# Reordered front, steps and end, and products grouped by kind, in a fused attention and feed-forward block

**Profiler page.** One profiled execution on the slowest core, in us unless ns is written; L12 is line 12 of the kernel. 1 busy time (PEld: TensorE's weight loads), 2 busy tenths in 40 slices (PEclk: granted clock), 3 DMA queues, 4 the chain that ended last, 5 costly groups with the idle time before them and its releaser, 6 DMA issues.

```text
span 66.7 us, 1526 instructions
## 1 busy us (share of the span) xinstructions
PE 60.0 (90%) x555; PEld 41.8 (63%) x555; DVE 40.1 (60%) x101; ACT 33.3 (50%) x74; POOL 29.1 (44%) x48
## 2 busy tenths in 40 slices
PE   0999999999998999599999999999899999996900
PEld 0998598575755746347647666766656556885800
DVE  2200355894967776359896949929839904085470
ACT  5200449203459664454960754693836683906620
POOL 4907989101988999997300079404000003000400
PEclk9999999999999999999999999999999999999999
DMA  0876000000000000000000000000002000200031
GB/s 0 189 168 196 2 0 0 0 0 1 11 1 1 1 1 1 1 1 15 1 1 1 1 1 10 6 1 1 1 0 80 1 10 0 79 0 0 0 111 46
DMA packets 3262, 1.57 MB, mean 23 GB/s; under 512 B 1336, under 2 KB 3256, under 8 KB 3256
## 3 DMA queue, kind: packets, MB, share of 16 engines
q1 hardware_dynamic: 2528, 1.48, 7.8%
q10 hardware_dynamic: 696, 0.00, 0.5%
q0 software_dynamic: 32, 0.00, 0.0%
HBM read 0.92 MB, written 0.52 MB: 22 GB/s over the span
## 4 chain that ended last, share of the span: by engine, by line
PE 64%; issue 11%; DVE 11%; ACT 7%; POOL 2%; POOLq 1%; DVEq 0%
PE M L599 17%; PE E L609 8%; PE OB L623 7%; PE M L536 7%; PE XA L559 5%; DVE mx L417 4%; ACT ex L300 3%; PE XA L550 2%; PE XB L649 2%; PE XB L657 2%; PE XB L653 2%; PE XA L574 2%; PE XB L550 1%; PE XB L658 1%; PE E L671 1%
## 5 line engine op out<-in xcount | busy, mean ns | idle before, releaser
L417 DVE TENSOR_REDUCE mx<-M 128x2 f32<-128x512 f32 x32 | 20.7, 681 | 7.1 <-PE M L599 7.1
L300 ACT ACTIVATE ex<-E 128x512 f32<-128x512 f32 x28 | 15.2, 594 | 11.1 <-PE E L609 11.0
L599 PE MATMUL M<-K,Q 32*128 32x256 f32 x128 | 19.3, 403 | 0.0
L609 PE MATMUL E<-Q,K 32*128 32x256 f32 x120 | 18.9, 400 | 0.0
L599 PEld LDWEIGHTS M<-K,Q 32*128 32x128 f32 x128 | 12.3, 191 | 5.2 <-issue 3.6
L609 PEld LDWEIGHTS E<-Q,K 32*128 32x128 f32 x120 | 12.0, 184 | 1.2 <-issue 0.7
L204 POOL TENSOR_SCALAR pick<-qidx_f 128x128 f32<-128x128 f32 x16 | 10.3, 646 | 1.2
L225 POOL TENSOR_TENSOR res<-yr,x 128x256 f32<-128x256 f32 x3 | 2.2, 727 | 18.1 <-DVE yr L460 18.1
L210 POOL TENSOR_SCALAR K<-kq,keep,kb 128x256 f32<-128x256 f32 x6 | 3.3, 558 | 11.0 <-ACT kq L275 10.9
L623 PE MATMUL OB<-ex,vp 128*32 128x256 f32 x96 | 6.4, 385 | 0.0
L536 PE MATMUL M<-ident 128*128 128x128 f32 x22 | 4.7, 396 | 1.5 <-POOL ident L192 1.5
(11 more groups left out here) (145 smaller groups left out, 86.4 us busy)
## 6 DMA issues: line engine op xcount, KB each, us to landing
xs<-in_x_dram SPq DMA_DIRECT2D x4, 128.0 KB, 2.4
Q<-mxt SPq DMA_DIRECT2D x32, 1.0 KB
out_dram<-res SPq DMA_DIRECT2D x3, 128.0 KB, 1.7
wqkv_n<-in_L_conv_Wqkv_dram SPq DMA_DIRECT2D x1, 192.0 KB, 3.0
out_dram<-res SPq DMA_DIRECT2D x2, 64.0 KB, 1.5
qidx_i<-in_L_ffn_qidx_dram SPq DMA_DIRECT2D x1, 64.0 KB, 2.6
wproj_n<-in_L_conv_Wproj_dram SPq DMA_DIRECT2D x1, 64.0 KB, 2.4
wffn_n<-in_L_ffn_W_dram SPq DMA_DIRECT2D x1, 64.0 KB, 2.3
```

Of the source, the lines that this page charges most:

```text
L300: act.activation(ex[:, w % NE, :, :].rearrange("p t q -> p (t q)"), E[:, w % NX, :], ACT.Exp, scale=float(D) ** -0.5).then_inc(ex_ok, 1)
L417: dve.tensor_reduce(mx[:, u % 2, :, i], M[:, n % NM, :].rearrange("p (t k) -> p t k", t=NT), AX_X, ALU.max, negate=True).then_inc(max_ok, 1)
L599: last = pe.matmul(M[:, (n + k) % NM, t * T:(t + 1) * T], Q2[r, b, e, t::2], K1[r, b, e, :], start=True, stop=True)
L609: last = pe.matmul(bank[:, t * T:(t + 1) * T], K1[r, bv, ev, t * P:(t + 1) * P], Q2[r, bv, ev, :], start=True, stop=True)
```

**Old kernel.**

| | before |
|---|---|
| time, median of 3 runs | 68.66 us (68.34 to 68.75) |
| the profiled execution: its time | 68.79 us |
| the profiled execution: its span | 66.7 us |
| TensorE matmul busy | 60.0 us (90%), 555 instructions |
| TensorE weight load busy | 41.8 us (63%) |
| VectorE busy | 40.1 us (60%) |
| ScalarE busy | 33.3 us (50%) |
| GpSimd busy | 29.1 us (44%) |
| loads of x: issue to landing, median | 2.4 us |
| granted TensorE clock | 1.00 |

**Computes.**

```python
x = x + _L0_conv_ref(_ln_c(x), gamma, beta, Wqkv, bqkv, Wproj, bproj)
t = _to_tokens(x)
t = t + _L0_ffn_ref(_ln_t(t), qidx, scales, W)
x = _from_tokens(t, x)

# _ln_c, _ln_t: layer norm over the 128 channels
# _L0_conv_ref: a second layer norm with gamma and beta, then 8 heads of size 16:
t = t @ Wqkv.T + bqkv
Q, K, V = jnp.split(t.reshape(B, hw, 8, 48).transpose(0, 2, 1, 3), 3, axis=-1)
A = jax.nn.softmax(jnp.einsum('bhqd,bhkd->bhqk', Q, K) / scale, axis=-1)
O = jnp.einsum('bhqk,bhkd->bhqd', A, V)      # then @ Wproj.T + bproj
# _L0_ffn_ref
w_lora = (NF4_TABLE[qidx].reshape(-1, 16) * scales[:, None]).reshape(qidx.shape)
out = (x @ w_lora.T) @ W.T
```

**Modification.** In the front, the first load is issued in two halves from two queues, the warming transposes go from 18 to 8 and the four later ones go. In the steps, the tables move the norms, projections and values of later images to earlier steps, VectorE turns the attention output back ahead of the maxima, and ScalarE instead of VectorE copies the turned weights. Within a step the four products for the maxima are now issued first and the four for the exponentials behind them; before, they alternated in pairs. In the end, products and VectorE's additions are reordered. The fourth maximum takes another bank, and some banks are exchanged.

```diff
-        CENTRE = {2: 2, 6: 3}
-        VARIANCE = {3: 2, 8: 3}
-        KQ = {1: 1, 4: 2, 10: 3}
-        VALUES = {2: 1, 6: 2, 12: 3}
-        WX, BPV, W2, JOIN = 0, 1, 9, 14
+        CENTRE = {1: 2, 4: 3}
+        VARIANCE = {2: 2, 6: 3}
+        KQ = {2: 1, 4: 2, 8: 3}
+        VALUES = {3: 1, 6: 2, 10: 3}
+        WX, BPV, W2, JOIN = 0, 8, 9, 14
         OUT = {10: 0, 14: 1}
         FFN = {12: 0}
         HQ = T // 2
-        bank_xc = lambda b: XB if b in (1, 2) else XA
+        bank_xc = lambda b: XB if b else XA
...
-        last_bank = (XB[:, :, :].rearrange("p a q -> p (a q)"), E[:, 0, :])
-        last_x1 = (last_bank[0][:, HQ:2 * HQ], E[:, 1, 0:HQ])
-        last_y = (last_bank[0][:, 3 * HQ:4 * HQ], E[:, 1, HQ:2 * HQ])
+        last_bank = (XB[:, :, :].rearrange("p a q -> p (a q)"), M[:, 0, :])
+        last_x1 = (last_bank[0][:, HQ:2 * HQ], M[:, 1, 0:HQ])
+        last_y = (last_bank[0][:, 3 * HQ:4 * HQ], M[:, 1, HQ:2 * HQ])
+
+        def max_bank(n):
+
+            return E[:, 1, :] if n == 3 else M[:, (n if n < 3 else n - 1) % NM, :]
+
+        def exp_bank(w):
+
+            return M[:, w % 2, :] if w in (2 * NU - 4, 2 * NU - 3) else E[:, w % NX, :]
...
-            sp.dma_start(xs[:, 0, :], x_v[0]).then_inc(x_in[0], 16)
+            sp.dma_start(xs[:, 0, 0:HQ], x_v[0][:, 0:HQ]).then_inc(x_in[0], 16)
...
+            act.dma_start(xs[:, 0, HQ:T], x_v[0][:, HQ:T]).then_inc(x_in[0], 16)
...
-            keep_v(0, M[:, 2, 0:T])
-
-            def half_exponentials(w, h, bank):
+            keep_v(0, E[:, 0, 0:T])
+            act.wait_ge(pe_wx, 1)
+            act.activation(wx_t[:, :, :].rearrange("c a o -> c (a o)"), XB[:, 0, :], ACT.Copy).then_inc(wx_ok, 1)
...
                     scaled(FFN[s - 1])
                 if s + 2 in OUT:
                     block_turn(OUT[s + 2])
+                if s + 1 in OUT:
+                    turn_back(OUT[s + 1])
                 maximum(2 * s)
...
-            def last_sum(h):
+            def last_x(h):
                 dve.wait_ge(pe_x1y, h + 1)
-                if h == 0:
-
-                    dve.wait_ge(ln2_ok, L + 1)
-                    dve.wait_ge(res_ok, 2)
                 dve.tensor_tensor(half(x1, h), last_x1[h], xb[:, h * HQ:(h + 1) * HQ], ALU.add).then_inc(x1_ok, 1)
+
+            def last_scaled(h):
                 dve.wait_ge(r2_ok, L + 1 + h)
                 dve.tensor_tensor(half(yr, h), last_y[h], half(r2, h), ALU.mult).then_inc(yr_ok, 1)
+
+            def last_sum(h):
...
+            dve.wait_ge(res_ok, 2)
+            dve.wait_ge(ln2_ok, L + 1)
+            last_x(0)
+            last_scaled(0)
+            last_x(1)
+            last_scaled(1)
+            last_sum(1)
             last_sum(0)
-            last_sum(1)
 
...
-                    if u == 1:
-                        pe.wait_ge(v_ok, 1)
                 if v is not None:
                     bv, ev = divmod(v // 2, 2)
                     w = 2 * v
+                    if v == 0:
+                        pe.wait_ge(v_ok, 1)
+                        pe.wait_ge(max_ok, 4)
                     pe.wait_ge(m_in[v % 2], 32 * (v // 2 + 1))
-                for t in range(NT):
-                    if u is not None:
+                if u is not None:
+                    for t in range(NT):
                         for k, i in enumerate(row_groups(u)):
                             r = slice(32 * i, 32 * i + 32)
-                            if t == 0 and n + k >= NM:
-                                pe.wait_ge(max_ok, n + k + 1 - NM)
-                            last = pe.matmul(M[:, (n + k) % NM, t * T:(t + 1) * T], Q2[r, b, e, t::2],
+                            if t == 0 and n + k >= 4:
+                                pe.wait_ge(max_ok, n + k - NM + (1 if n + k >= 7 else 0))
+                            last = pe.matmul(max_bank(n + k)[:, t * T:(t + 1) * T], Q2[r, b, e, t::2],
                                              K1[r, b, e, :], start=True, stop=True)
                             if t == NT - 1:
                                 last.then_inc(pe_max, 1)
-                    if v is not None:
+                if v is not None:
+                    for t in range(NT):
                         for k, i in enumerate(row_groups(v)):
                             r = slice(32 * i, 32 * i + 32)
-                            if t == 0 and NX <= w < 2 * NU - 2:
-                                pe.wait_ge(ex_ok, w + k + 1 - NX)
-                            bank = E[:, (w + k) % NX, :] if w < 2 * NU - 2 else M[:, k, :]
-                            last = pe.matmul(bank[:, t * T:(t + 1) * T], K1[r, bv, ev, t * P:(t + 1) * P],
+                            if t == 0 and w >= NX:
+                                if v == NU - 2:
+                                    pe.wait_ge(max_ok, 2 * NU)
+                                else:
+                                    pe.wait_ge(ex_ok, w + k + 1 - (2 * NX if v == NU - 1 else NX))
+                            last = pe.matmul(exp_bank(w + k)[:, t * T:(t + 1) * T], K1[r, bv, ev, t * P:(t + 1) * P],
                                              Q2[r, bv, ev, :], start=True, stop=True)
                             if t == NT - 1:
                                 last.then_inc(pe_s, 1)
...
-            keep_warm(18, M[:, 0, 0:P])
+            keep_warm(8, M[:, 0, 0:P])
...
-            keep_warm(4, M[:, 0, 0:P])
             pe.wait_ge(xn_ok, 1)
             project(OB[:, 0, :], 0, 1).then_inc(pe_k, 1)
             project(XA[:, 0, :], 0, 0).then_inc(pe_q, 1)
+            values(0, E[:, 0, 0:T])
             variance(1)
-            values(0, M[:, 2, 0:T])
...
+                if s in CENTRE:
+                    centre(CENTRE[s])
+                if s in VALUES:
+                    values(VALUES[s], XA[:, :, :].rearrange("p a q -> p (a q)"))
                 if s in OUT:
                     centre2(OUT[s])
                 if s in FFN:
                     feed_forward(FFN[s])
-                if s in VALUES:
-                    values(VALUES[s], XA[:, :, :].rearrange("p a q -> p (a q)"))
-                if s in CENTRE:
-                    centre(CENTRE[s])
                 if s in VARIANCE:
                     variance(VARIANCE[s])
 
-            scores(NU)
-            feed_forward(1)
-            scores(NU + 1)
-            project_out(2)
-            scores(NU + 2)
-            attend_half(6, 0, OB)
-            centre2(2)
-            attend_half(6, 1, XA)
-            attend_half(7, 0, OB)
-            attend_half(7, 1, XA)
-            feed_forward(2)
-
 
             def half(h):
                 return slice(h * HQ, (h + 1) * HQ)
 
             def fixed_part(h):
                 pe.matmul(last_bank[h][:, 0:HQ], cmat[:, :], xb[:, half(h)], start=True, stop=False)
+                if h:
+                    pe.matmul(last_y[h], w2c_t[:, :], xb[:, half(h)], start=True, stop=False)
 
             def centred(h):
                 pe.wait_ge(ot_ok, L + 1 + h)
                 pe.matmul(last_bank[h][:, 0:HQ], wj_t[:, 0, :], ot[:, 1, half(h)], start=False, stop=True).then_inc(pe_xc2, 1)
 
             def sums(h):
-                pe.matmul(last_x1[h], wproj_t, ot[:, 1, half(h)], start=True, stop=True)
-                pe.matmul(last_y[h], w2c_t[:, :], xb[:, half(h)], start=True, stop=False)
-                pe.matmul(last_y[h], wj_t[:, 1, :], ot[:, 1, half(h)], start=False, stop=True).then_inc(pe_x1y, 1)
+                if h == 0:
+                    pe.matmul(last_y[h], w2c_t[:, :], xb[:, half(h)], start=True, stop=False)
+                pe.matmul(last_y[h], wj_t[:, 1, :], ot[:, 1, half(h)], start=False, stop=True)
+                pe.matmul(last_x1[h], wproj_t, ot[:, 1, half(h)], start=True, stop=True).then_inc(pe_x1y, 1)
 
             def last_variance(h):
                 pe.wait_ge(sq2_ok, L + 1 + h)
                 pe.matmul(last_bank[h][:, T:T + HQ], jmat[:, :], sq2[:, 1, half(h)], start=True, stop=True).then_inc(pe_y, 1)
 
+            scores(NU)
+            scores(NU + 1)
+            feed_forward(1)
+            scores(NU + 2)
+            project_out(2)
+            attend_half(6, 0, OB)
+            attend_half(6, 1, XA)
+            attend_half(7, 0, OB)
             pe.wait_ge(xb_ok, 1)
             pe.wait_ge(yr_ok, 2)
+            centre2(2)
+            attend_half(7, 1, XA)
             fixed_part(0)
+            centred(0)
             fixed_part(1)
-            centred(0)
+            feed_forward(2)
             centred(1)
             pe.wait_ge(sq2_ok, L + 1)
             sums(0)
```

More of the change, by code:

```diff
@@ L182, in _ @@
                 store(b)
-            for h in range(2):
-                sp.wait_ge(last_ok, h + 1)
+            for h in (1, 0):
+                sp.wait_ge(last_ok, 2 - h)
                 sp.dma_start(out_v[L][:, h * HQ:(h + 1) * HQ], res[:, L, h * HQ:(h + 1) * HQ]).then_inc(stored, 16)
@@ L225, in add_back, with add_picks @@
```

(52 more changed lines are left out.)

**Predicted.** TensorE, busy for 60.0 of 66.7 us, was taken as the bound. The terms -1.7 -1.2 +0.6 -0.3 = -2.6 us led from 68.66 to about 66.1, stated as 66.3 us, 8 times in 10 between 64.4 and 69.4.

**Effect.** Change in run time: -5.0%.

The changed kernel is faster: the ratio of its time to that of the kernel before is 0.9499, 95% interval 0.941 to 0.9588. The median of four executions is 65.92 us (64.99 to 72.33) against 68.5 us (68.08 to 68.75). The other two took 64.99 and 65.06 us, which by the ratio is 3.4 us less than before.

A forecast was written before the change was run, and what follows sets the result against it.

The forecast's parts named there:

- The front: Start of the kernel: eight warming transposes instead of eighteen free TensorE earlier, winning 1.7 of the possible 2.0 us.
- a slower clock in the front: At the start, fewer warming products slow the clock, which would only take back part of the 1.7 us.
- The steps: Within the steps, turning the attention output back ahead of the maxima, with earlier projections: 1.2 us less waiting.
- The order of the products within a step: Grouping maxima and exponential products by kind in 13 steps: 0.1 us a step, 1.3 us, half hidden, +0.6 us.
- The feared case: In 13 steps, row groups start in order: 0.43 us each, +5.6 us, about 71.0 us; slower by over 1% 0.16.
- The end: End of the kernel: both halves' additions regrouped and the last fixed product moved ahead, -0.3 us.

**Why the prediction was near in the sum and wrong in three of its terms.**

The main cause of the faster kernel, worth about half of the gain, is the shorter front: the first useful product no longer stands behind 18 warming transposes. It starts at 3.27 instead of 5.41 us, and the first score product 1.74 us earlier. TensorE does not stand still less over the whole: outside its matmuls the span has 6.8 us, against 6.7 before, while its busy time fell by 3.8 us, of which the warming transposes are 2.7 (4.10 and 0.60 against 1.97). By the traces the span shrank by 3.7 us: 1.74 in the front, 1.07 in the steps, 0.89 from step 15 to the end. The prediction said 66.3 us; the median was 65.92, and the ratio to the kernel before, 0.9499, stands for about 65.1. That the forecast lies so near the median is luck: by the ratio it is 1.2 us too high.

The front was forecast at -1.7 us, because 18 warming transposes kept TensorE busy until 5.4 us while the first image was there at about 3.3, and because the bias loads would hold the chain before the whole 2 us were won. The first half is so, and the size came out: the first score product came 1.74 us earlier. The second half is so, but more by the loads' issue than by their landing. Of the 2.14 us by which the first product starts earlier, 0.32 were lost because ScalarE was still issuing the three bias loads until 4.64 us and took the squares only then, and 0.17 because the bias addition waited for the last of them, landed at 6.81, and the normalisation stood behind it. The issue ended 0.5 us later than before because the half load of x had been put ahead of it. The whole load, issued at 0.73, landed 2.5 us later, the half ones at about 3.0; by these numbers, an estimate, splitting the load could win at most 0.2 us at the first product and cost more behind it. No run took the split back alone.

With the new start of the front alone in the old kernel the time fell by 2.2% (0.9778, 0.9696 to 0.9859), 1.5 us. With only the number of transposes put back to 18 in the changed kernel it rose by 1.1 us, to 66.16 us, and the first score product came 0.82 us later. So the front is the largest single part. About half of it by the trace is the ten transposes; the other 0.92 us belong to the four later ones, the split load and the moved products together, and were not divided further. A size read from one execution also varies: with the products in pairs again and the same front, the first score product started at 9.68 us and not 9.50.

The prediction also held that a slower clock in the front would only take back part of the 1.7 us. In the one trace with a fall, of the old kernel with the new front, the mean granted clock was 0.58 from 12 to 20 us and that execution took 70.56 us, 3.6 us above the median of its kernel. Whether the fewer warming products bring it about is not shown.

The steps were forecast at -1.2 us, mostly by turning the attention output back ahead of the maxima. The size was near, -1.07 us, but by luck, for this step of the prediction was wrong: it took 1.29 us of VectorE's work on the chain of waits as time that could be won. TensorE was busy with the score products of the next step until 46.87 us in the old trace, and the projection that needed the turned output started at 46.94, so 0.07 us was all that the wait was worth. After the change the stretch from the start of that step's score products to the projection took 1.47 us (42.66 to 44.13) instead of 1.55 (45.39 to 46.94). What the steps did win lies elsewhere: 0.88 us between the steps 6 and 8, where the old kernel let TensorE stand for 0.68 us until ScalarE had copied image 2's values out of the bank that image 3's centring was to overwrite. The prediction counted on the earlier projections too, but on no wait for a bank. The new tables put that centring into an earlier step and another bank. That is read from the two traces, and no run changed the bank alone. The rest is a balance of work moved between steps: 0.33 us more in steps 8 to 11, 0.49 less in steps 12 to 14.

The order of the products within a step was forecast to cost 0.6 us, as a compromise between nothing and one pass of 0.21 us in each of 13 steps. It cost nothing that the times show. With the products in pairs again and all else as in the changed kernel, the time was 65.08 us, the ratio 0.9489 against 0.9499, and the span 63.0 us in both. In the trace the exponential products start 0.03 us behind the maxima products although the program has all four maxima products ahead of them, and a full step takes 1.16 us against 1.15. At most some 0.2 us over fifteen steps are left open by the two traces. The feared case, two passes lost a step and 71.0 us, rested on row groups that wait for each other in program order, and here they did not.

The end was forecast at -0.3 us, by regrouped additions on VectorE and a product moved ahead. This term was mis-sized, and for another reason: it measured -0.89 us. VectorE's last additions took 1.77 us from first to last both before (62.99 to 64.76) and after (59.00 to 60.77), so the regrouping gave nothing there; it even brought the two halves' results closer together, so that the second store stood behind the issue of the first, and from the last addition to the end it took 2.23 us instead of 1.94. The gain came in front of them: the score products of the last unit started 4.87 us behind step 15 instead of 6.20, because the output projection of image 2 no longer stands ahead of them and units on different row groups run side by side. Of this the pairing of units 13 and 14 is the small part: with it undone, and the last unit still ahead of the projection, the last unit started as early (4.88 us), and the kernel took 65.3 us, 0.29 us more by the trace from step 15 to the end, within the intervals of the times. The last unit now starts as the transfer of its maxima lands, issued at 48.80 and landed at 50.86 us; but TensorE had other products until 50.83, so a faster transfer alone would win almost nothing. That the move of the projection is what gave most of it is argued from the three traces; it wasn't run alone. After the last unit's start the kernel lost 0.44 us, 0.29 of them behind the last addition.

The terms of the sum made -2.6 us and the span fell by 3.7. The difference is 0.6 us of cost in the order of products that was not there and 0.6 us of gain at the end that was not seen, less 0.1 in the steps.

**What to carry to other kernels.**

Where two kinds of small products use different row groups of the array, their order in the program was free here, and may be chosen by what they wait for; what cost time, as far as these traces tell, was a product over the full array that stood between them. A wait on the chain is worth only the time in which the waiting engine had nothing else in its list: look at what TensorE did right up to the product that waited, before counting the other engine's work as a gain. Warming products are to end when the first data land. Before a load is put on an engine's queue to bring it forward, look at what that engine issues behind it and when its first computation is due: here three bias loads took ScalarE 2.47 us to issue and held up its first squares. And a bank that another engine still reads is to be traded for a free one before anything else is moved.

**What the runs showed of the hardware.**

The passes of products on different row groups were recorded in another order than the program's: four passes of a later kind at 46.06 and 46.38 us, before passes at 46.58 of an earlier one. The eight products took 1.16 us together.

The issue of three bias loads of 0.5 KB each took ScalarE's queue 2.47 us (2.17 to 4.64), and ScalarE's first computation on data began at 4.69, though the product that it reads ended at 4.33.

In the profiled execution of the old kernel with the new front, the granted clock fell right behind the front. The windows of that trace (stretch, length, busy time and count of each engine, granted clock, DMA):

```profile
9.00:12.00 3.00, 2.84 (x21) 2.10 (x21) 2.49 (x5) 1.69 (x5) 2.68 (x5) 1.00 0.00 0
12.00:20.00 8.00, 7.95 (x35) 5.15 (x36) 3.85 (x10) 1.36 (x3) 4.28 (x8) 0.58 0.00 1
20.00:30.00 10.00, 9.12 (x92) 5.64 (x92) 6.54 (x13) 6.11 (x13) 7.61 (x11) 1.00 0.01 2
```

From 12 to 20 us the mean granted clock was 0.58, near the lower of the two levels (1.2 of 2.4 GHz), and four maxima products took 2.08 us instead of 1.14; TensorE had been busy 2.84 of the 3 us before. Whether fewer warming products make such a fall likelier is open; no run settles it.

The first centring product took 1.06 us in the traces before and after and 0.60 us in the changed kernel with 18 transposes, with a granted clock of 1.00 recorded over the front before and after. The kernel before had 18 transposes too, so their number alone does not decide it. The variance product behind it started at 5.12 or 5.13 in the changed kernel, in the changed kernel with its score products in pairs again and in the old kernel with the new front, and took 0.70, 1.09 and 1.22 us. The record of the clock does not show these differences; the lengths of the products do.
